# Row maxima of attention: products over one head's 64 rows, issued in pairs

## What was changed

The order of a step with maxima in it is changed: `M` 0 and 1 come together at its start, `QK` 0 and 1 follow, and `M` 2 and 3 come together after `S`. The matmul of `M` takes the 64 rows of its own head alone, from `qst` and `kst`, at partition 0 for the even and 64 for the odd head, in place of all 128 rows. The banks stay the same, 6 and 7 in turn. Steps without maxima and the start of the list keep their order.

```diff
     m = maxima_chunk(u + LEAD)
-    order = m[0] + [("QK", u, 0)] + m[1] + [("QK", u, 1)] + m[2] + [("O", u - 2, 0), ("QK", u, 2)] + FILL_MID.get(u, [])
+    order = m[0] + m[1] + [("QK", u, 0), ("QK", u, 1), ("O", u - 2, 0)] + m[2] + m[3][:1] + [("QK", u, 2)] + FILL_MID.get(u, [])
     order += [("AV", u - 1, 0)]
-    order += m[3][:1] + [("T", i, k) for i in range(T) for k in range(KF) if u == QUADS * i + 2 * k + 3]
+    order += [("T", i, k) for i in range(T) for k in range(KF) if u == QUADS * i + 2 * k + 3]
     order += m[3][1:] + [("QK", u, 3)] + FILL.get(u, [])
...
-                    pe.matmul(wait_bank(pe, "M", (u, n)), qst[:, u % RING, n // 2, n % 2, :], kst[:, 2 * q + n // 2, :],
+                    half = slice(64 * (n % 2), 64 * (n % 2 + 1))
+                    pe.matmul(wait_bank(pe, "M", (u, n)), qst[half, u % RING, n // 2, n % 2, :], kst[half, 2 * q + n // 2, :],
                               start=True, stop=True).then_inc(filled("M", (u, n)), 1)
```

## The computation

```python
def _L1_xattn_ref(x, ctx, pos_map, ctx_pos_map, Wq, Wkv, Wout, bout):
    ...
    q = apply_axial_rope(q, pos_map)
    k = apply_axial_rope(k, ctx_pos_map)
    scale = 1.0 / np.sqrt(HEAD_DIM).astype(np.float32)
    logits = jnp.einsum('bqhd,bkhd->bhqk', q, k) * scale
    w = jax.nn.softmax(logits, axis=-1)
    attn = jnp.einsum('bhqk,bkhd->bqhd', w, v)
    attn = attn.reshape(b, n, N_HEADS * HEAD_DIM)
    return attn @ Wout + bout
...
    x = x + _L0_xattn_ref(_layernorm(x, axis=-1), ctx_1024, L0_xattn_Wq, L0_xattn_bq, L0_xattn_Wk, L0_xattn_bk)
    x = x + _L0_ffn_ref(_layernorm(x, axis=-1), L0_ffn_router_weight, L0_ffn_router_bias, L0_ffn_w1, L0_ffn_b1, L0_ffn_w2, L0_ffn_b2)
    x = x + _L1_xattn_ref(_layernorm(x, axis=-1), ctx_1024, fside_BxSx2_0, fside_BxSx2_0, L1_xattn_Wq, L1_xattn_Wkv, L1_xattn_Wout, L1_xattn_bout)
    x = x + _L1_ffn_ref(_layernorm(x, axis=-1), L1_ffn_weight, L1_ffn_bias)
```

## The kernel as it stood

| | |
|---|---|
| Median of 3 runs | 217.85 us (216.91 to 217.97) |
| Profiled execution | span 215.5 us on its slowest core, core 6 |
| TensorE matmul | 189.0 us busy, 88% |
| TensorE weight load | 156.5 us, 73% |
| VectorE | 150.3 us, 70% |
| ScalarE | 116.8 us, 54% |
| `M`, 64 matmuls (L585) | 30.6 us busy, 489 ns each |
| Maxima on VectorE, 64 (L1008) | 42.4 us busy, 688 ns each |
| Exponentials on ScalarE, 64 (L804) | 36.6 us busy, 597 ns each |
| `QK`, 128 matmuls (L607) | 30.6 us busy, 332 ns each |

### Its profile

How to read it: one execution, slowest core, us unless ns; L and a number is a source line. 1 busy time by engine, 2 the same in 40 slices (tenths; PEclk the granted TensorE clock), 3 DMA queues, 4 the chain that set the end, 5 groups by cost and what they waited for, 6 DMA issues and landing times.

```text
span 215.5 us, 3861 instructions; the slowest of 8 cores (204.6 to 215.5 us)
## 1 busy us (share of the span) xinstructions
PE 189.0 (88%) x1386; PEld 156.5 (73%) x1386; DVE 150.3 (70%) x241; ACT 116.8 (54%) x232; POOL 116.6 (54%) x183
## 2 busy tenths in 40 slices
PE   8689339999937999399999979999999999999784
PEld 5468138879936898299887766887878888768573
DVE  2789994679999998942242798678777787743362
ACT  3257316145875029223723787878777787767400
POOL 3335950189999999993042877566654740003020
PEclk9789856888875888757888888888888888888999
DMA  5999100097441050310005300000000000000002
GB/s 135 297 307 344 53 0 3 9 298 278 158 155 79 2 195 0 134 64 0 0 0 198 97 0 1 4 1 4 2 5 2 4 1 4 1 4 5 0 0 97
DMA packets 4210, 15.85 MB, mean 74 GB/s; under 512 B 480, under 2 KB 1248, under 8 KB 2784
## 3 DMA queue, kind: packets, MB, share of 16 engines
q1 hardware_dynamic: 4192, 15.62, 21.9%
HBM read 15.02 MB, written 0.52 MB: 72 GB/s over the span
## 4 chain that ended last, share of the span: by engine, by line
PE 55%; POOL 22%; DVE 12%; ACT 5%; DMA 2%; issue 2%; SPq 0%; POOLq 0%; ACTq 0%; DVEq 0%
PE banks L382 20%; PE banks L618 9%; PE banks L607 9%; PE banks L585 9%; POOL kstg L1109 5%; POOL rbuf L1091 5%; POOL kr L1099 4%; DVE att L910 4%; POOL kr L1096 3%; DMA wqk<-in_wqk 2%; POOL kstg L1107 2%; POOL kstg L1106 2%; PE banks L441 2%; PE banks L500 2%; PE banks L591 1%
## 5 line engine op out<-in xcount | busy, mean ns | idle before, releaser
L1008 DVE TENSOR_REDUCE nmx<-banks 128x1 f32<-128x512 f32 x64 | 42.4, 688 | 15.1 <-PE banks L585 14.7
L804 ACT ACTIVATE wt<-banks 128x512 f32<-128x512 f32 x64 | 36.6, 597 | 5.1 <-PE banks L607 4.1
L607 PE MATMUL banks<-qst,kst 128*128 128x256 f32 x128 | 30.6, 332 | 0.5 <-ACT wt L804 0.4
L585 PE MATMUL banks<-kst,qst 128*128 128x512 f32 x64 | 30.6, 489 | 0.0
L607 PEld LDWEIGHTS banks<-qst,kst 128*128 128x128 f32 x128 | 23.7, 218 | 5.3 <-ACT wt L804 2.7
L1065 POOL TENSOR_TENSOR rstd<-veps,small_sb 128x1 f32<-128x1 f32 x8 | 4.4, 553 | 33.5 <-DVE veps L870 33.5
L382 PE MATMUL banks<-x2h,w1h 128*128 128x256 f32 x64 | 20.5, 320 | 0.0
L618 PE MATMUL banks<-wt,va 128*17 128x128 f32 x512 | 19.7, 303 | 0.5 <-ACT wt L804 0.5
L382 PE MATMUL banks<-x2l,w1h 128*128 128x256 f32 x64 | 20.1, 315 | 0.0
L382 PE MATMUL banks<-x2h,w1l 128*128 128x256 f32 x64 | 20.1, 315 | 0.0
L382 PE MATMUL banks<-w2h,gh 128*128 128x512 f32 x32 | 15.0, 468 | 4.7 <-ACT w2h L699 4.7
(11 more groups left out here) (181 smaller groups left out, 477.0 us busy)
## 6 DMA issues: line engine op xcount, KB each, us to landing
w1r<-in_w SPq DMA_DIRECT2D x4, 1024.0 KB, 12.5
w2r<-in_w SPq DMA_DIRECT2D x4, 1024.0 KB, 8.3
wkv<-in_wkv SPq DMA_DIRECT2D x2, 512.0 KB, 7.4
w1r<-in_l_wq SPq DMA_DIRECT2D x1, 1024.0 KB, 5.2
w2r<-in_l_wout SPq DMA_DIRECT2D x1, 1024.0 KB, 4.9
w2r<-in_l_wt SPq DMA_DIRECT2D x1, 1024.0 KB, 4.9
ct<-in_ctx SPq DMA_DIRECT2D x2, 256.0 KB, 4.2
x<-in_x SPq DMA_DIRECT2D x1, 512.0 KB, 6.9
```

Of the source, the lines that this page charges most:

```text
L585: pe.matmul(wait_bank(pe, "M", (u, n)), qst[:, u % RING, n // 2, n % 2, :], kst[:, 2 * q + n // 2, :], start=True, stop=True).then_inc(fil ...
L607: mm = pe.matmul(bank[number % SCORE_BANKS][:, pr * 2 * P:(pr + 1) * 2 * P], kst[:, 2 * q + pr, cols(n)], qst[:, u % RING, pr].rearrange(" ...
L804: act.activation(wt[:, number % WT_RING, :], bank[number % SCORE_BANKS], ACT.Exp, scale=float(HD) ** -0.5).then_inc(exp_done, 1)
L1008: dve.tensor_reduce(nmx[:, u, n:n + 1], group(dve, "M", (u, n)), AX.X, ALU.max, negate=True).then_inc(emptied("M", (u, n)), 1)
```

## Timing with the edit

Run time went up by 5.8%.

The changed kernel takes 229.98 us (228.73 to 232.08) against 217.78 us (216.91 to 217.97, now four executions): the ratio is 1.0583, with a 95% interval of 1.0507 to 1.066. The forecast was 224 us, slower; the direction holds, the loss is twice the forecast.

A forecast was written before the change was run, and what follows sets the result against it. TensorE was taken to set the pace in the attention; each pair pays 0.19 + 0.25 + 0.11 and saves 0.27 us, so 26 x 0.28 = 7.3 us, less about 1, on 217.78 us gives 224 us, range 212 to 230.

The forecast's parts named there:

- the sum: Over thirteen attention steps with two pairs each: 26 x 0.28 = 7.3 us lost, less about 1 us.
- The change of shape: Around each pair, going from 128 rows to 64 and back drains the array: 0.19 + 0.25 + 0.11 us paid.
- The halves run side by side: In each pair of maxima products, the array's two halves work at once, saving about 0.27 us a pair.
- The 1 us taken off for existing waits: In the steps, about 1 us of the loss falls where TensorE waits for ScalarE anyway.
- The way to the other side: Row halves switch without a drain: 26 x 0.27 = 7 us off, less about 1 us of waits, 212 us; faster 0.28.

## Looking back

### Why the prediction had the direction and half of the size

**The main cause.** The kernel became 12.2 us slower mostly because the products for the maxima take 64 rows, and that in two places. Ahead of the 13 steps that hold maxima, twelve such products bring TensorE's granted clock down to 0.50: put alone into the old kernel they cost 2.65% (213.2 to 213.8 us against 207.7 to 208.6). In the steps, each change between 128 and 64 rows holds TensorE up by more than the halves give back: with the new order and 64 rows in the steps alone the kernel takes 3.44% more (214.9 to 215.4 us), of which the new order by itself, with 128 rows everywhere, makes 1.1%. The two together are 6.1%; the whole change was measured at 5.8%.

**The step that failed: the sum took in the 13 steps only.** The forecast was 26 pairs at 0.28 us, less 1 us for waits, about 6 us. The edit of the rows also holds for the twelve products ahead of the steps, which are not in pairs between scores, and the sum had no term for them. There the way from the first product for the maxima to the first score grew from 10.3 to between 14.9 and 16.1 us, some 0.5 us of it by the order; on the cores where the low clock lasted into the steps (20 to 24 us) these took some 2.2 us more again. That is the missing half. Most of it is the clock and not the extra changes of shape. With the second pair of each step later and 128 rows ahead of the steps, the clock fell on one core alone, for 3.4 us, and that core needed 11.87 us for this stretch where the other seven needed 10.27 to 10.30: 0.46 us lost for each microsecond at the low level. With the twelve products alone changed the clock was low for about 9 us of the stretch, so some 4 of the 5.1 us lost are the clock's (an estimate from these numbers).

**The change of shape costs time: this held, at a smaller price.** The prediction read it from the gaps around the product with the values and carried it over to the new pairs, 0.55 us for going in and coming out at a clock of 0.81. In the changed kernel at 0.81, a score, a first pair and the next score start at 150.83, 151.28 and 151.77 us: 0.94 us, where the old kernel needs 0.27 us for a score and 0.27 us for one product, so 0.40 us are the change of shape. With 64 rows in the old order, where each product stands alone, a product between two scores took 0.39 us longer at a clock of 1.00, and a step of four grew by 0.89 us, 0.22 us a product. The Trainium skill, TensorEngine Tiling (Array Packing), Key Properties, states that changing the tiling mode drains TensorE (lets it run empty); the trace agrees, with those 0.39 us.

**The halves run side by side: this held too, but for one pair in two.** The forecast gave each pair 0.27 us. With both products of a pair forced into the same half the step grew by 0.40 us, so an overlapping pair gives 0.20 us at a clock of 1.00, where one product takes 0.23 us. The Trainium skill, TensorE: Matmul & The Clock Gate, Part 3 (Packing small matmuls), says that matmuls in different row groups run concurrently; the trace agrees, with two products within 0.55 us where one takes 0.55. But the second pair of a step didn't overlap: with two banks, its second product waited 0.2 to 0.3 us until VectorE had read the first pair, and the two took 0.97 us. The prediction had not looked at who frees that bank.

**The loss in the steps came out near the forecast by luck.** On a core whose clock was 0.81 through all of them, 13 steps went from 57.9 to 63.7 us: 5.8 us, where 6.3 were forecast. But a first pair lost 0.40 - 0.27 = 0.13 us and not 0.28, and what that left short was made up by the second pair without its overlap and by the order. At a clock of 1.00, 1.55 of 6.17 us come from the order alone and 4.6 from the rows. The 1 us taken off for existing waits went the other way: the new order added waits.

**The way to the other side** (no drain, 212 us) is ruled out by the kernel with lone 64-row products in the old order, 5.1% slower.

**What stays open** is what it is about the 64-row products that brings the clock down. It isn't idle time that the records show: in the 5 us from the first product for the maxima on, ahead of any fall, TensorE was busy for 3.57 us with the twelve products alone changed and for 3.53 us in the kernel before, where the clock held. It ran 17 matmuls there and not 20, and no run tells the fewer matmuls from the fewer rows. The stretch is a delicate one without the change too: with 128 rows there, the clock fell on one of eight cores in one run. And where lone 64-row products stood in the steps only, the clock stayed at 1.00 on all eight cores; whether the idle time ahead of the steps has a part in it, no run shows.

### What to carry to other kernels

Half the rows and two products side by side saved 0.20 us a pair here, and one visit to the 64-row shape between products over 128 rows cost 0.39 us. So one pair at a time doesn't pay; by these numbers two pairs in one visit would about break even (an estimate, which no run here tried). Before counting on an overlap, look at who frees the second bank. And when a matmul's form changes, list every place that the line serves, and look at the granted clock in each of them: almost half of this loss was made by twelve products outside the loop.

### What the runs showed of the hardware

- Twelve matmuls over 64 rows among full ones were enough for the granted clock to go to 0.50 on all eight cores, for 10 to 24 us, with TensorE's records as busy ahead of the fall as before (3.57 and 3.53 of 5 us). With lone 64-row products in the steps alone (four in each 4.9 us, 64 us long) the clock stayed at 1.00 on all eight cores of the profiled execution, so it isn't the form alone. In one run with 128 rows ahead of the steps it fell on one core for 3.4 us.
- With both products of a pair in one half of the array, the clock fell in the steps on three of eight cores, for 3.4 to 27.3 us, and the two with the long falls took 223.6 and 223.7 us where the five with none took 213.0 to 216.2. With the halves apart it fell on none in the steps. Two things differ between these runs, the half and that every second product is over zeros, so which of them does it isn't shown.
